# A Mamba block with experts on one core: conv halves read from PSUM, two elementwise pieces moved to ScalarE, the small pieces placed anew

**Trace summary.** The page is one execution under the profiler, slowest core; times in us unless marked ns, Lnnn a source line. Parts: engine busy times, 40 slices in busy tenths (PEclk is TensorE's granted clock), DMA queues, the critical chain, the costliest instruction groups (busy, mean ns, idle before and its releaser), DMA issues.

```text
span 1342.9 us, 19074 instructions
## 1 busy us (share of the span) xinstructions
PE 1136.3 (85%) x5715; PEld 795.3 (59%) x5715; DVE 1182.3 (88%) x1100; ACT 859.7 (64%) x1436; POOL 1102.9 (82%) x713
## 2 busy tenths in 40 slices
PE   6496988979889798898969889797897979889887
PEld 4364755657566575756647566564755657566554
DVE  5498898998989889898998989989898998989994
ACT  4555675757667566675757767566675757767563
POOL 1579897888988979788887988989888888988895
PEclk9698998989999898998999999899998989999899
DMA  4333343432433324334433343334334343343341
GB/s 97 94 98 117 103 115 103 129 110 94 127 110 112 116 88 127 97 110 124 126 111 94 104 127 116 96 107 130 96 110 125 111 124 96 104 125 113 109 142 47
DMA packets 78297, 147.20 MB, mean 110 GB/s; under 512 B 9466, under 2 KB 27842, under 8 KB 78274
## 3 DMA queue, kind: packets, MB, share of 16 engines
q1 hardware_dynamic: 78274, 146.92, 36.7%
HBM read 141.12 MB, written 5.77 MB: 109 GB/s over the span
## 4 chain that ended last, share of the span: by engine, by line
DVE 47%; PE 17%; issue 16%; DVEq 8%; ACT 6%; DMA 3%; POOL 2%; SPq 1%; ACTq 0%; POOLq 0%
DVE h L856 26%; DVE ps L847 7%; DVE ps L850 6%; DVEq L730 5%; PE ps L871 5%; PE ps L884 3%; DMA xt<-in_L_attn_x_dram 3%; DVE rest_then_yz L723 3%; PE ps L1003 2%; PE ps L929 2%; PE ps L1012 2%; POOL hg L395 1%; DVEq L688 1%; DVE dtu L731 1%; ACT xn L470 1%
## 5 line engine op out<-in xcount | busy, mean ns | idle before, releaser
L448 POOL TENSOR_TENSOR hC<-h,Cs 128x1024 f32<-128x1024 f32 x256 | 608.6, 2377 | 153.4 <-DVE h L856 128.3
L856 DVE TENSOR_TENSOR_SCAN h<-dA,ps 128x1024 f32<-128x1024 f32 x256 | 584.6, 2284 | 24.7 <-issue 0.2
L595 ACT ACTIVATE dA<-dt,a_neg 128x511 f32<-128x511 f32 x512 | 340.4, 715 | 84.1 <-DVE h L856 83.7
L395 POOL TENSOR_TENSOR hg<-relu_s,Gs 128x512 f32<-128x512 f32 x256 | 353.5, 1381 | 9.2 <-PE ps L1003 6.6
L1003 PE MATMUL ps<-hg,val_sb 128*128 128x512 f32 x512 | 285.7, 642 | 21.2 <-POOL hg L395 21.2
L871 PE MATMUL ps<-ident,hC 128*128 128x128 f32 x2062 | 285.2, 284 | 14.0 <-POOL hC L448 7.1
L871 PEld LDWEIGHTS ps<-ident,hC 128*128 128x128 f32 x2062 | 251.0, 146 | 61.1 <-issue 29.5
L884 PE MATMUL ps<-xnT,key_t 128*128 128x512 f32 x768 | 258.8, 448 | 7.1 <-DVE outb L752 7.1
L1012 PE MATMUL ps<-bc,pick_b 96*128 96x512 f32 x256 | 155.4, 607 | 101.4 <-DVE h L856 101.2
L647 ACT ACTIVATE relu_s<-ps 128x512 f32<-128x512 f32 x256 | 152.0, 594 | 130.8 <-PE ps L884 129.6
L1012 PEld LDWEIGHTS ps<-bc,pick_b 96*128 96x128 f32 x256 | 49.9, 195 | 221.6 <-DVE h L856 191.6
(11 more groups left out here) (111 smaller groups left out, 1218.1 us busy)
## 6 DMA issues: line engine op xcount, KB each, us to landing
Cs<-c_rows SPq DMA_DIRECT2D x128, 512.0 KB, 3.9
Gs<-g_rows SPq DMA_DIRECT2D x256, 256.0 KB, 4.1
xt<-in_L_attn_x_dram SPq DMA_DIRECT2D x16, 256.0 KB, 4.2
out_dram<-outb SPq DMA_DIRECT2D x16, 256.0 KB, 3.8
g_rows<-gT SPq DMA_DIRECT2D x16, 64.0 KB, 5.0
c_rows<-rows SPq DMA_DIRECT2D x16, 32.0 KB, 1.6
hC<-in_L_attn_in_proj_w_dram SPq DMA_DIRECT2D x1, 256.0 KB, 3.0
hC<-n_L_attn_out_proj_w_dram SPq DMA_DIRECT2D x1, 128.0 KB
```

The costliest lines, as they stand in the source:

```text
L395: nc.gpsimd.tensor_tensor(hg[:, i % 2], relu_s[:, i % 4], Gs[:, i // 2 % 2, i % 2], ALU.mult).then_inc(hg_ready, 1)
L448: nc.gpsimd.tensor_tensor(hC[:, i % 4], h[:, i % 2], c_row, ALU.mult).then_inc(hc_ready, 1)
L595: last = nc.scalar.activation(dA[:, i % 2, hh, 1:L], dt[:, s.par, hh, 1:L], ACT.Exp, scale=a_neg[:, hh, i:i + 1])
L856: nc.vector.tensor_tensor_scan(h[:, i % 2].rearrange("p h t -> p (h t)"), dA[:, i % 2].rearrange("p h t -> p (h t)"), ps[:, low:low + 2].r ...
```

**Old kernel.**

| | before |
|---|---|
| median of three executions | 1336.51 us (1332.68 to 1339.31) |
| profiled execution, its own time | 1344.92 us |
| its span in the trace | 1342.9 us |
| VectorE busy | 1182.3 us (88%) |
| TensorE matmul busy | 1136.3 us (85%) |
| GpSimd busy | 1102.9 us (82%) |
| ScalarE busy | 859.7 us (64%) |
| mean granted TensorE clock | 0.939 of full speed |
| chain that ended last, by engine | VectorE 47%, TensorE 17%, issue 16%, VectorE's sequencer 8%, ScalarE 6% |

**Task.**

```python
xn = layernorm(x)                        # outer norm, no gains
# attention part, on xn
xn2 = layernorm(xn) * ln_g + ln_b
xp, z = split(xn2 @ in_proj_w.T)         # 256 channels each
xc = silu(causal_conv4(xp) + conv_b)
dt, Bm, Cm = split(xc @ x_proj_w.T)      # 8, 16, 16
dt = softplus(dt @ dt_proj_w.T + dt_proj_b)
h_t = exp(dt * A) * h_(t-1) + (dt * xc) * Bm      # 16 states, 512 steps
y = (sum_n h * Cm + xc * D) * silu(z)
m = gelu(y @ out_proj_w.T)
g = m @ glu_w.T + glu_b
m = g[:, :128] * sigmoid(g[:, 128:])
# expert part, on xn: sigmoid gates, the best 4 of 32 kept
moe = sum_e gate_e * relu(xn @ keys_e) @ values_e
out = x + (m + xn) + moe
```

**Change tried.**

- The convolution is made in two parts of 512 columns, one for each half of the channels, and no longer in four of 256. ScalarE takes tanh of a part, and adds the bias to it in PSUM; VectorE multiplies from PSUM, one half at a time, and frees the bank itself.
- The rounding `(e + 1) - 1` within softplus goes from VectorE to ScalarE, as two operations.
- The residual `x + xn` goes from GpSimd to ScalarE, as `x * (1 + rstd) + shift`; GpSimd makes `1 + rstd`.
- The load of the next `x` is issued ahead of the waits for the first rows of C and the gates, which move from the end of one sequence's list to the start of the next.
- Pieces are placed anew.

```diff
-    CONVS = 2 * H
+    CONVS = H
-    AT = {"yT": 5, "m": 22, "glu": 33, "fin": 34, "xT": 7, "logits": 18, "conv0": 11, "conv1": 11, "conv2": 12,
-          "conv3": 12, "xdbl": 25, "dt": 29, "z0": 41, "z1": 43, "gT": 26}
-    AT_ACT = {"moe": 5, "xn": 6, "exp": 32, "ln": 34}
-    AT_DVE = {"yz": 4, "glu": 35, "fin": 37, "stats": 1, "xT": 9, "gates": 20, "xc": 16, "bc": 28,
-              "round": 35, "z0": 42, "z1": 44, "dt": 41}
-    AT_POOL = {"norm": 1, "chosen": 23, "rest": 35, "sum": 36, "residual": 36}
+    AT = {"yT": 5, "m": 10, "glu": 31, "fin": 34, "xT": 7, "logits": 19, "conv0": 13, "conv1": 16, "xdbl": 22,
+          "dt": 25, "z0": 40, "z1": 43, "gT": 28}
+    AT_ACT = {"xn": 4, "moe": 5, "exp": 28, "round": 29, "ln": 34, "residual": 40}
+    AT_DVE = {"yz": 4, "glu": 33, "fin": 36, "stats": 1, "xT": 10, "gates": 22, "xc0": 16, "xc1": 19, "bc": 26,
+              "z0": 41, "z1": 46, "dt": 44}
+    AT_POOL = {"norm": 1, "chosen": 24, "rest": 32, "sum": 36}
...
# SyncE
-                elif stage == "body":
-                    sp.wait_ge(xres_ready, s.b)
-                    load_x(after(s))
+                else:
+                    if stage == "body":
+                        sp.wait_ge(xres_ready, s.b)
+                        load_x(after(s))
+                    sp.wait_ge(hc_ready, s.b * N - 2)
+                    load_c(s, 0)
+                    sp.wait_ge(g_stored, 16 * s.b + 16)
+                    sp.wait_ge(hg_ready, s.b * N - 2)
+                    load_g(s, 0)
...
# ScalarE
+            def residual(s):
+                for j in range(T):
+                    last = nc.scalar.activation(xres[:, s.par, j], xt[:, s.par, j], ACT.Identity,
+                                                bias=shift[:, j:j + 1], scale=one_rstd[:, j:j + 1])
+                last.then_inc(xres_ready, 1)
...
-                nc.scalar.activation(cpre[:, hh, half], ps[:, RING + k, 0:L // 2], ACT.Identity,
-                                     bias=cb_half[:, hh:hh + 1])
-                nc.scalar.activation(cth[:, hh, half], ps[:, RING + k, 0:L // 2], ACT.Tanh,
-                                     bias=cb_half[:, hh:hh + 1]).then_inc(emptied[k], 1)
+                nc.scalar.activation(cth[:, part], ps[:, RING + k], ACT.Tanh, bias=cb_half[:, part:part + 1])
+                nc.scalar.activation(ps[:, RING + k], ps[:, RING + k], ACT.Identity,
+                                     bias=cb_half[:, part:part + 1]).then_inc(conv_ready, 1)
...
+            def front_round(s):
+                nc.scalar.drain()
+                nc.scalar.activation(drest[:], dexp[:], ACT.Copy, bias=1.0)
+                nc.scalar.drain()
+                nc.scalar.activation(drest[:], drest[:], ACT.Copy, bias=-1.0).then_inc(rounded_ready, 1)
...
# VectorE
-                wait_emptied(dve, stage, now, "conv3")
-                nc.vector.scalar_tensor_tensor(xc[:], cth[:], 1.0, cpre[:], ALU.add, ALU.mult).then_inc(xc_ready, 1)
+                dve.wait_ge(conv_ready, CONVS * s.b + part + 1)
+                k, _ = ring(stage, now, f"conv{part}")
+                nc.vector.scalar_tensor_tensor(xc[:, part], cth[:, part], 1.0, ps[:, RING + k], ALU.add,
+                                               ALU.mult).then_inc(emptied[k], 1)
...
-                nc.vector.tensor_scalar(drest[:], dexp[:], 1.0, 1.0, ALU.add, ALU.subtract).then_inc(rounded_ready, 1)
...
# TensorE
-                        last = nc.tensor.matmul(ps[:, RING + k, 0:L // 2], conv_t[:, a, tap, hh],
-                                                xn2T[:, b, start + tap:start + tap + L // 2],
+                        last = nc.tensor.matmul(ps[:, RING + k], conv_t[:, a, tap, part], xn2T[:, b, tap:tap + L],
                                                 start=(tap + a + b == 0), stop=(tap + a == TAPS))
```

More of the change, by code:

```diff
@@ L71, in mamba_moe @@
     BACK = {"yT0", "yT1", "m", "g1", "g0", "fin0", "fin1"}
-    FRONT = ["xnT", "xn2T", "conv0", "conv1", "conv2", "conv3", "xdbl", "logits", "dt0", "dt1", "z0", "z1", "gT"]
+    FRONT = ["xnT", "xn2T", "conv0", "conv1", "xdbl", "logits", "dt0", "dt1", "z0", "z1", "gT"]
     ORDER = [j for i in range(N) for j in MISC[3 * i] + [f"S{i}"] + MISC[3 * i + 1] + MISC[3 * i + 2]]
@@ L143, in mamba_moe @@
         rstd = sb("rstd", [P, 2, T])
+        one_rstd = sb("one_rstd", [P, T])
         vtmp = sb("vtmp", [P, T])
@@ L153, in mamba_moe @@
         xn2T = sb("xn2T", [P, 2, TAPS - 1 + L], f32r)
-        cpre = drelu = sb("conv_then_relu", [P, H, L])
+        drelu = sb("relu", [P, H, L])
         cth = dln = sb("tanh_then_log", [P, H, L])
@@ L206, in mamba_moe @@
         scan_done, hc_ready, y_done, moe_done = sem("scan_done"), sem("hc_ready"), sem("y_done"), sem("moe_done")
-        exp_ready = sem("exp_ready")
         rounded_ready, rest_ready, sum_ready = sem("rounded_ready"), sem("rest_ready"), sem("sum_ready")
@@ L211, in mamba_moe @@
         mv_ready, rstd_ready, xn_ready, xres_ready = sem("mv_ready"), sem("rstd_ready"), sem("xn_ready"), sem("xres_ready")
-        gtop_ready, xc_ready, hi_ready, dtr_ready = sem("gtop_ready"), sem("xc_ready"), sem("hi_ready"), sem("dtr_ready")
+        gtop_ready, conv_ready, hi_ready, dtr_ready = sem("gtop_ready"), sem("conv_ready"), sem("hi_ready"), sem("dtr_ready")
         xn2T_full = sem("xn2T_full")
@@ L320, in body @@
                             store_out(stage, s, before(s))
-                        if stage == "last":
-                            break
+                        break
                     if stage != "first" or k >= 1:
                         sp.wait_ge(hc_ready, s.b * N + 2 * k)
[L325 to L330, removed]
+                    load_c(s, k + 1)
                     if stage != "first" or k >= 1:
                         sp.wait_ge(hg_ready, s.b * N + 2 * k)
[L333 to L336, removed]
+                    load_g(s, k + 1)
             walk(sp, body)
@@ L357, in norm_scales @@
                 pool.wait_ge(mv_ready, s.b + 1)
+                if s is not first_seq:
+                    pool.wait_ge(xres_ready, s.b)
                 nc.gpsimd.tensor_tensor(vtmp[:], mv[:, :, 1], eps[:], ALU.add)
@@ L364, in norm_scales @@
                 nc.gpsimd.tensor_tensor(vtmp[:], mv[:, :, 1], rstd[:, 0], ALU.mult)
+                nc.gpsimd.tensor_tensor(one_rstd[:], rstd[:, 0], ones[:, 0:T], ALU.add)
                 nc.gpsimd.drain()
@@ L370, in norm_scales @@
                 nc.gpsimd.tensor_tensor(rstd[:, 1], vtmp[:], minus_half[:], ALU.pow).then_inc(rstd_ready, 1)
-            def residual(s):
-                pool.wait_ge(xn_ready, s.b + 1)
-                nc.gpsimd.tensor_tensor(xres[:, s.par], xt[:, s.par], xn[:], ALU.add).then_inc(xres_ready, 1)
             def softplus_rest(s):
@@ L406, in _ @@
             norm_scales(first_seq)
-            residual(first_seq)
             chosen(first_seq)
@@ L422, in pieces @@
                         softplus_sum(after(s))
[L423 to L426, removed]
             def body(stage, s):
@@ L487, in front_conv @@
             def front_conv(stage, now, part):
-                hh, half = part // 2, slice(part % 2 * L // 2, (part % 2 + 1) * L // 2)
                 k = wait_filled(act, stage, now, f"conv{part}")
-                nc.scalar.activation(cpre[:, hh, half], ps[:, RING + k, 0:L // 2], ACT.Identity,
-                                     bias=cb_half[:, hh:hh + 1])
-                nc.scalar.activation(cth[:, hh, half], ps[:, RING + k, 0:L // 2], ACT.Tanh,
-                                     bias=cb_half[:, hh:hh + 1]).then_inc(emptied[k], 1)
+                nc.scalar.activation(cth[:, part], ps[:, RING + k], ACT.Tanh, bias=cb_half[:, part:part + 1])
+                nc.scalar.activation(ps[:, RING + k], ps[:, RING + k], ACT.Identity,
+                                     bias=cb_half[:, part:part + 1]).then_inc(conv_ready, 1)
             def front_z(stage, now, part):
@@ L524, in front_exp @@
                 nc.scalar.drain()
-                nc.scalar.activation(dexp[:], dexp[:], ACT.Exp, scale=-1.0).then_inc(exp_ready, 1)
+                nc.scalar.activation(dexp[:], dexp[:], ACT.Exp, scale=-1.0)
+            def front_round(s):
[3 more added lines that the diff above has]
+                nc.scalar.activation(drest[:], drest[:], ACT.Copy, bias=-1.0).then_inc(rounded_ready, 1)
             def front_ln(s):
-                act.wait_ge(exp_ready, s.b + 1)
                 nc.scalar.activation(dln[:], dexp[:], ACT.Ln, bias=1.0).then_inc(ln_ready, 1)
@@ L555, in _ @@
             front_xn(first_seq)
+            residual(first_seq)
             act.wait_ge(prep_pe, 1)
@@ L582, in _ @@
             front_exp(first_seq)
+            front_round(first_seq)
             front_ln(first_seq)
@@ L627, in pieces @@
                         front_exp(after(s))
+                    if at == AT_ACT["residual"]:
+                        if stage != "first":
+                            wait_emptied(act, stage, s, "fin1")
```

(28 more changed lines are left out.)

**Predicted.** It took VectorE to pace the kernel: 5.8 us per sequence leave, 1.6 and 0.2 us come back, about 4 us over 15 looped sequences, some 60 us, giving 1276 us; 1238 to 1314 us in 8 of 10 cases.

**After the run.** The kernel now needs 5.2% more time.

The changed kernel takes 1407.06 us (median; 1404.63 to 1410.78) against 1337.91 us in the same comparison: a ratio of 1.0523, 95% interval 1.048 to 1.0566. Slower by 69 us, some 4.6 us in each of the 15 looped sequences. The two profiled executions lie 60 us apart (1342.9 and 1402.9 us).

A forecast was written before the change was run, and what follows sets the result against it.

The forecast's parts named there:

- the list of what comes back: New VectorE waits per sequence: 1.6 us for both convolution halves, 0.2 us for two rounding passes moved to ScalarE.
- ScalarE's rounding: Two passes of about 1.06 us in the steps that hold softplus; ScalarE has room for most, 0.2 us comes back.
- What leaves VectorE: Per sequence, the softplus rounding, 2.49 us, leaves entirely, and about 1.13 us of the convolution product's 2.46 us.
- The waits ahead of the transposed halves: VectorE waits 3.15 us per sequence there; with norm two places earlier, halves one later, some 2.2 us go.
- The convolution's new waits: TensorE's convolution starts one or two places early, next half needs the bank freed: VectorE waits 0.8 us per half.
- The rival named for the slower side: Steps 4 to 11, crowded, bound by TensorE and ScalarE; late dt delays next sequence; about 1345 us; slower 0.07.
- The forecast's 60 us: Total gain claimed: about 4 us per sequence left over, over 15 looped sequences some 60 us.

**Why the prediction was wrong.**

It said 1276 us, faster, within 1238 to 1314 us; 1407 us came out. The main cause of the loss is one pair of places: the split of B (VectorE's subtraction that empties one of the two ring banks) was put behind the scan of step 8, while TensorE's `dt` (the matmuls for the step sizes), which needs the bank that the split frees, was put ahead of it. TensorE then stood for some 2.4 us in every sequence, and behind that its granted clock was 0.58 to 0.60 over 8.2 us in 12 of 15 sequences. With the split alone moved ahead of the scan, one place earlier, the kernel took 1321.5 us, 1.6% less than before, where the change as made took 5.2% more.

The step that failed is the list of what comes back. It held two waits of VectorE, 1.6 us for the convolution and 0.2 us for ScalarE's rounding, 1.8 us per sequence; 12.9 us came. The largest, 7.6 us ahead of the GLU product, and with it 1.5 us ahead of a step's product, were put at nothing: the list priced each moved piece by itself, and not the order of two pieces on different engines that share a bank.

- **What leaves VectorE** (said: the rounding, 2.49 us, and 1.13 us of the convolution's product): right. The rounding, 2.37 us on average over the loop, is gone, and the product went from 2.45 us to two of 0.688 us, 1.08 us less. The removed work was even more than said: the sum that makes dt and the product `dtu` fell from 2.93 and 2.13 us to 1.21 and 1.23 us.
- **The waits ahead of the transposed halves** (said: 2.2 of 3.15 us go): right. The wait ahead of `xnT`, 29.0 us in 14 sequences before, is 0.8 us after; that ahead of `xn2T` stayed, 13.8 us.
- **The convolution's new waits** (said: 0.8 us for each half): the direction was right, the size wrong. It was 40.8 us in 14 sequences, 2.9 us each, 1.46 us for each half, and no run changed that.
- **The order of `bc` (the split) and `dt` across two engines**: not looked at, though the tables of places show it: 28 ahead of 29 before, 26 behind 25 after. The wait ahead of the GLU product, 7.6 us in each sequence, is the end of that: with the split moved it is 3.3 us. With the GLU pieces moved back two places instead it goes, but 3.2 us come back as a wait of the scans for the decay, and the kernel still took 1372.9 us. With the stop filled by matmuls of zero weights, which kept the clock up but not the start early, it took 1369.0 us: if the two add up, about half of what the order cost was the slow clock, the other half the late start.
- **ScalarE's rounding** (said: it has room for most, 0.2 us): too small beside the late `dt`. With the rounding left out and nothing else moved the kernel took 1367.4 us, 3.0 us less per sequence. But the room is there when the places are right: with the split and the GLU pieces moved and the rounding still on ScalarE, VectorE didn't wait for the GLU, and 0.4 us per sequence for the decay.
- **The residual on ScalarE** was in no term. Its four operations, 1.64 us, stand ahead of the first tanh of z, and the z product's wait for that tanh grew from 3.0 to 15.4 us in 14 sequences; that the residual is the reason is read from the timeline, and no run shows it.
- **The rival named for the slower side** (pieces crowded into steps 4 to 11, so that TensorE and ScalarE bound them, 1345 us) had the waits in the right steps, but it had the crowding as the cause. The crowding alone isn't enough: with the split moved and every other piece as crowded as the change has it, the kernel is faster than before.

The sum by measured terms, per sequence: 2.4 us (rounding), 1.1 (convolution's product), 2.6 (dt and dtu) and 2.0 (`xnT` wait) leave, 8.1 us; 7.6 (GLU), 2.9 (convolution), 1.5 (product) and 0.9 (z: 15.4 us of waits in 14 sequences against 3.0) come, 12.9 us. The difference, 4.8 us, times 15 is 72 us; 69 were measured, and 60 between the two profiled executions. With the split and the GLU pieces both moved the kernel took 1298.2 us, 44.7 us (3.4%) less than the kernel before beside it. So the work that left VectorE was worth something; the places of the pieces took it back. The forecast's 60 us weren't reached even then: what came back was 4.6 us per sequence, the convolution's 2.9 and z's 1.7 (1.9 against 0.2 before), in place of 1.8.

**What to carry to other kernels.**

When pieces move between in-order engines that pass a small ring of banks, list for each bank who frees it and who takes it next, and compare their places on the two engines: a piece one place too late on one engine stops the other for a whole long instruction. Judge room on an engine by its queue in the very steps in question, not by its mean busy share. When a long wait shows up, look for the first stop ahead of it in time; moving the instruction that waits moved part of the wait to the next one here, while moving the first cause by one place gave 91 us.

**What the runs showed of the hardware that was not expected.**

Behind a stop of 2.38 us TensorE ran for the most part at the lower of its clock levels (1.2 of 2.4 GHz): over the 8.2 us from the end of the stop the granted clock was 0.58 to 0.60 of full in 12 of 15 sequences and 0.79 in three, and filling most of the stop with matmuls of zero weights brought it to 1.00 in 14 of 15, kept `dt` at 1.98 us and gained 44 us. When the clock falls differs: with the rounding left out `dt` took 1.98 us behind the same stop in some sequences (0.79 over the 8.2 us) and 3.78 us in others (0.50 to 0.59). The Trainium skill, "TensorE: Matmul & The Clock Gate", Part 1, says that the throttled clock is the default and activity releases it. The trace agrees: 0.58 behind the stop, 1.00 with the stop filled.

VectorE's sum of two operands in SBUF took more than twice as long beside GpSimd. The timeline of the kernel before, where GpSimd's product starts just ahead of it:

```profile
763.36 2.38 POOL L448 TENSOR_TENSOR hC<-h,Cs 128x1024 f32<-128x1024 f32 x1
...
763.81 3.00 DVE L729 TENSOR_TENSOR dt<-tanh_then_log,rest_then_yz 128x1024 f32<-128x1024 f32 x1
...
765.68 2.27 POOL L395 TENSOR_TENSOR hg<-relu_s,Gs 128x512 f32<-128x512 f32 x1
```

And the timeline of the kernel after, where GpSimd has nothing to do then:

```profile
719.17 1.25 POOL L390 TENSOR_TENSOR hg<-relu_s,Gs 128x512 f32<-128x512 f32 x1
...
720.46 1.20 DVE L735 TENSOR_TENSOR dt<-tanh_then_log,rest_then_yz 128x1024 f32<-128x1024 f32 x1
...
723.23 2.35 POOL L438 TENSOR_TENSOR hC<-h,Cs 128x1024 f32<-128x1024 f32 x1 [2.80 <-DVE dtu L737]
```

3.00 us against 1.20 us for the same sum (2.93 and 1.21 us on average). GpSimd's product ends at 765.74 us, and the sum ends 1.07 us later, about its time alone; GpSimd's next product is longer too, 2.27 us against 1.25 us. The Trainium skill, "SBUF — State Buffer", section "Who interferes with whom", says that a VectorE instruction with two inputs in SBUF contends with a GpSimd instruction that reads SBUF. This agrees with the 3.00 and 1.20 us.
